# Attention with a top-2 expert layer on one core: results added in DRAM, own staging tiles, and the projections of four chunks moved beside the scores

**Profile.** How to read it: one execution, slowest core, us unless ns; L and a number is a source line. 1 busy time by engine, 2 the same in 40 slices (tenths; PEclk the granted TensorE clock), 3 DMA queues, 4 the chain that set the end, 5 groups by cost and what they waited for, 6 DMA issues and landing times.

```text
span 1031.3 us, 17126 instructions
## 1 busy us (share of the span) xinstructions
PE 906.4 (88%) x5469; PEld 411.0 (40%) x5469; DVE 684.9 (66%) x807; ACT 680.3 (66%) x1452; POOL 419.3 (41%) x639
## 2 busy tenths in 40 slices
PE   6275598994879999999999999999999999999870
PEld 5142233331434454444444454444444544333220
DVE  6145588883377767777777767777777677888100
ACT  2040356773448877888877887778887788787630
POOL 8454004774153222323222222222232223288786
PEclk8595558996569999999999999999999999999875
DMA  4359301233222223333333332333332222133234
GB/s 125 92 154 278 126 22 48 74 108 105 64 58 62 82 71 97 82 84 84 83 104 84 83 84 84 83 84 86 83 84 86 79 80 72 47 38 38 34 53 85
DMA packets 99354, 86.84 MB, mean 84 GB/s; under 512 B 13496, under 2 KB 86848, under 8 KB 99264
## 3 DMA queue, kind: packets, MB, share of 16 engines
q1 hardware_dynamic: 85968, 72.21, 25.2%
q0 software_dynamic: 12560, 13.39, 5.9%
q10 hardware_dynamic: 736, 0.14, 0.1%
HBM read 58.68 MB, written 26.49 MB: 83 GB/s over the span
## 4 chain that ended last, share of the span: by engine, by line
PE 67%; POOL 10%; issue 7%; ACT 6%; DVE 5%; DMA 2%; SPq 2%; POOLq 0%; ACTq 0%; DVEq 0%
PE ps L896 21%; PE ps L879 20%; PE ps L868 9%; PE ps L933 7%; POOL slots L385 6%; ACT probs L499 5%; PE ps L919 5%; POOL x_sb L423 3%; PE ps L909 2%; POOL probs L361 1%; DVE maxima L736 1%; PE ps L923 1%; DMA qk<-m_rows 1%; DVE m_parts L746 1%; DVE attn L759 1%
## 5 line engine op out<-in xcount | busy, mean ns | idle before, releaser
L736 DVE TENSOR_REDUCE maxima<-ps 128x1 f32<-128x1024 f32 x512 | 610.4, 1221 | 251.7 <-PE ps L879 250.7
L499 ACT ACTIVATE probs<-ps 128x512 f32<-128x512 f32 x1024 | 538.9, 604 | 150.8 <-PE ps L868 150.6
L868 PE MATMUL ps<-qk 36*128 36x512 f32 x1024 | 399.0, 475 | 31.0 <-DMA qk<-m_rows 18.7
L879 PE MATMUL ps<-qk 34*128 34x512 f32 x1024 | 356.9, 457 | 31.6 <-issue 22.6
L896 PE MATMUL ps<-probs,v_all 128*9 128x512 f32 x2048 | 286.9, 635 | 0.0
L879 PEld LDWEIGHTS ps<-qk 34*128 34x128 f32 x1024 | 166.1, 197 | 254.7 <-DVE maxima L736 135.2
L403 POOL TENSOR_TENSOR gxu<-gu 128x256 f32<-128x256 f32 x72 | 52.5, 730 | 419.8 <-ACT gu L535 419.8
L868 PEld LDWEIGHTS ps<-qk 36*128 36x128 f32 x1024 | 171.6, 194 | 112.1 <-ACT probs L499 85.1
L423 POOL DMA_INDIRECT x_sb<-results,slot x64 | 99.2, 1549 | 34.1 <-issue 18.0
L385 POOL DMA_INDIRECT slots<-x_sb,slot x64 | 61.4, 960 | 89.2 <-DVE x_sb L730 70.0
L933 PE MATMUL ps<-xg_T,gu_w 128*128 128x128 f32 x576 | 83.6, 290 | 0.1
(11 more groups left out here) (124 smaller groups left out, 463.0 us busy)
## 6 DMA issues: line engine op xcount, KB each, us to landing
gu_w<-L_ffn_w_gate SPq DMA_DIRECT2D x72, 128.0 KB, 2.1
gu_w<-L_ffn_w_up SPq DMA_DIRECT2D x72, 128.0 KB, 2.2
dn_w<-L_ffn_w_down SPq DMA_DIRECT2D x72, 128.0 KB, 2.1
qk<-q_parts SPq DMA_DIRECT2D x128, 64.0 KB, 2.7
qk<-k_parts SPq DMA_DIRECT2D x128, 64.0 KB, 2.7
k_parts<-probs SPq DMA_DIRECT2D x24, 256.0 KB, 3.2
slots<-y_acc POOLq DMA_DIRECT2D x9, 528.0 KB, 11.4
xg<-slots SPq DMA_DIRECT2D x72, 66.0 KB, 2.1
```

Of the source, the lines that this page charges most:

```text
L499: act.activation(probs[:, u % NPB, q, h, :], ps[:, s_bank(j), :], ACT.Exp).then_inc(s_read, 1)
L736: dve.tensor_reduce(maxima[:, p % 2, qt, h:h + 1], ps[:, x_bank(i):x_bank(i) + 2, :].rearrange("p a k -> p (a k)"), AX.X, ALU.max, negate= ...
L868: pe.matmul(ps[:, bank, :], t[r, 1, kt * P:(kt + 1) * P], t[r, 0, q * CH:(q + 1) * CH], start=True, stop=True).then_inc(s_filled, 1)
L879: mm = pe.matmul(ps[:, x_bank(i) + k, :], t[r, 0, qt * P:(qt + 1) * P], t[r, 1, k * CH:(k + 1) * CH], start=True, stop=True)
```

**Old kernel.**

- time, median of 3 runs: 1033.23 us (1033.08 to 1034.17)
- time of the profiled execution: 1033.09 us
- its span in the profile: 1031.3 us
- PE busy: 906.4 us, 88%
- DVE, ACT, POOL busy: 684.9, 680.3, 419.3 us
- mean granted TensorE clock: 0.894
- moved by DMA: 86.84 MB

**Computes.**

```python
x = L0_attn_inputs                       # (4, 1024, 128)
xn = _layernorm(x)
# attention: 16 heads of 8 columns
q, k, v = split_heads(xn @ Wq + bq), split_heads(xn @ Wk + bk), split_heads(xn @ Wv + bv)
weights = softmax(einsum('bhqd,bhkd->bhqk', q, k) / sqrt(8))
attn = einsum('bhqk,bhkd->bhqd', weights, v)  # heads joined, then @ Wo + bo
# experts: 8, each token takes the two with the largest logits
topk_vals, topk_idx = top_k(xn @ router_w.T, 2)
g = sigmoid(topk_vals); g = g / (g.sum(-1) + 1e-10)
for e in range(8):
    h = silu(xn @ w_gate[e]) * (xn @ w_up[e])          # 256 hidden
    out = out + ge[:, None] * (h @ w_down[e])
return x + attn + out
```

**Change tried.** Results are added in DRAM: `acc`, a copy of x with 128 spare rows ahead of it, takes each tile's result by one indirect DMA of POOL that adds (`add_result`), 72 in all, each waiting for the one before. Each row of a slot carries its token's number as a 133rd column (XW is E + 5); empty slots point to the spare rows. The 64 gathers, the store of results, the second load of x and POOL's bias addition go; SP loads the four batches of `acc` behind the last add, and DVE adds bias and attention (`sum_batch`, units 252 to 255).

Staging tiles have memory of their own, and ACT's wait at unit 0 goes. Chunks 2 to 7 are normalised by ACT, the low parts of chunks 0, 1 and 4 to 7 are made by DVE, and POOL makes those of chunks 2 and 3, behind the stores of zeros. Projections go through the three shared PSUM banks as numbered jobs ("turn", "q", "k", "v"), with the logits apart ("lg"). Transposes and logits of all chunks stand in units -11 to -6, projections of chunks 2 and 3 in units -11 to -8, and those of chunks 4 to 7 at units 4, 12, 20 and 28. SP loads pairs 0 to 2 behind the stores of chunks 0 and 1, and stores the other chunks inside the unit loop. Routing starts at unit -4. Clusters start at unit 44 and stand 2.75 units apart.

```diff
-XW = E + 4
+XW = E + 5
-FF0 = 38
+FF0 = 44
-    return FF0 + 5 * c // 2
+    return FF0 + 11 * c // 4
...
-TURN_AT = {c - 2 - LX: c for c in range(2, NC)}
-PROJECT_AT = {c - 1 - LX: c for c in range(2, NC)}
-UPPER_AT = {c - LX: c for c in range(2, NC)}
-ROUTE_AT = {r: r for r in range(12)}
-RANKS_AT = 4
+REST = range(2, NC)
+LATE = range(4, NC)
+
+CHUNK_AT = {}
+for _c in REST:
+    _q = 8 * (_c - 2) + 3 if _c not in LATE else 4 * (LX + 4 + 8 * (_c - 4)) + 1
+    _gap = 2 if _c not in LATE else 1
+    for _job, _step in (("turn", 4 * (_c - 2)), ("lg", 4 * (_c - 2) + 2), ("q", _q), ("k", _q + _gap), ("v", _q + 2 * _gap)):
+        CHUNK_AT.setdefault((_step // 4 - LX, _step % 4), []).append((_job, _c))
+UPPER_AT = {u: c for (u, n), jobs in CHUNK_AT.items() for job, c in jobs if job == "k"}
+LOGITS_AT = NC - 2 - LX
+ROUTE_AT = {r - 4: r for r in range(12)}
+SUM_AT = {U - 4 + b: b for b in range(B)}
+RANKS_AT = 0
...
-        results_dram = dram("results", [TILES * P, E], F32)
+        acc_dram = dram("acc", [P + T, E], F32)
...
-        stage = probs[:, :, :, :, :].rearrange("p n a h q -> p (n a h q)")
-        qk_st = stage[:, 0:2048].rearrange("p (s z t) -> p s z t", s=2, z=2)
...
+        qk_st, hi_st, lo_st = (sb(n, [P, 2, 2, CH]) for n in ("qk_st", "hi_st", "lo_st"))
...
             store_parts(0)
             store_parts(1)
-            load_pair(0)
-            for c in range(2, NC):
-                store_parts(c)
-                if c % 2 == 1:
-                    load_pair(c // 2)
+            for p in range(NQ - 1):
+                load_pair(p)
             for u in UNITS:
-                if u >= KT and u % KT == 0 and u // KT + NQ - 1 < NP:
+                if u - 1 in UPPER_AT:
+                    store_parts(UPPER_AT[u - 1])
+                if u >= 0 and u % KT == 0 and u // KT + NQ - 1 < NP:
                     load_pair(u // KT + NQ - 1)
+                if u == 4:
+                    sp.dma_start(acc_dram[P:P + T, :], x.rearrange("b s e -> (b s) e")).then_inc(acc_set, 16)
+                    sp.dma_start(acc_dram[0:P, :], x[0, 0:P, :]).then_inc(acc_set, 16)
...
-                    sp.dma_start(x_sb[:, :, 0:E], x_t).then_inc(base_in, 16)
...
-                        store_result(c - 2)
...
+            sp.wait_ge(added, 16 * TILES)
+            for b in range(B):
+                sp.dma_start(x_sb[:, b * n:(b + 1) * n, 0:E],
+                             acc_dram[P + b * S:P + (b + 1) * S, :].rearrange("(m p) e -> p m e", p=P)).then_inc(acc_in[b], 16)
...
-            norm(2)
-            norm(3)
-            for c in range(NC):
-                lower(c)
-                if c + 4 < NC:
-                    norm(c + 4)
             pieces = slots_dram.rearrange("(a p c) e -> a p (c e)", p=P, c=8)
+            pool.wait_ge(qk_in[0], LOADS)
             pool.wait_ge(zeros_ready, 1)
             for k in range(TILES // 8):
                 pool.dma_start(pieces[k], zeros).then_inc(zeros_stored, 16)
+            for c in range(2, LATE[0]):
+                lower(c)
...
+                pool.tensor_scalar(ids[:, s:s + 1], xg[:, s, E + 4:E + 5], rows_f[:, 0:1], None, ALU.max).then_inc(gate_step, 1)
...
+            def add_result(t):
+                pool.wait_ge(s_read, s_full("rows", t + 2))
+                if t == 0:
+                    pool.wait_ge(acc_set, 32)
+                else:
+                    pool.wait_ge(added, 16 * t)
+                pool.indirect_dma_start(out=acc_dram, out_offset=bass.IndirectOffsetOnAxis(ap=ids[:, t % 4:t % 4 + 1], axis=0),
+                                        in_=result[:, t % 3, :], in_offset=None, compute_op=ALU.add).then_inc(added, 16)
+
             for t in range(TILES):
                 gate_of(t)
-                if t == 2:
-                    pool.wait_ge(base_in, 16)
-                    pool.tensor_tensor(x_sb[:, :, 0:E], x_sb[:, :, 0:E], bo_row[:, :].rearrange("p (a e) -> p a e", a=1)
-                                       .broadcast_to([P, NT, E]), ALU.add).then_inc(base_ready, 1)
                 hidden(t)
...
+                if t >= 1:
+                    add_result(t - 1)
+            add_result(TILES - 1)
...
+            def norm(c):
+                if c == REST[0]:
+                    act.wait_ge(rstd_ready, 2)
+                for j in range(TPC):
+                    n = c * TPC + j
+                    act.activation(x_sb[:, n, 0:E], x_sb[:, n, 0:E], ACT.Identity, scale=mom[:, 1, n:n + 1],
+                                   bias=mom[:, 5, n:n + 1]).then_inc(xn_rest, 1)
...
-                if u == 0:
-                    for c in range(NC):
-                        act.wait_ge(parts_stored[c], 80)
...
+                    if c < 2 or c in LATE:
+                        dve.wait_ge(hi_ready, 2 * c + z + 1)
+                        dve.tensor_tensor(lo_st[:, s, z, :], qk_st[:, s, z, :], hi_st[:, s, z, :], ALU.subtract).then_inc(lo_ready, 1)
...
+            def sum_batch(b):
+                n = slice(b * NT // B, (b + 1) * NT // B)
+                dve.wait_ge(acc_in[b], 16)
+                if b == 0:
+                    dve.wait_ge(bo_ready, 1)
+                dve.tensor_tensor(x_sb[:, n, 0:E], x_sb[:, n, 0:E],
+                                  bo_row[:, :].rearrange("p (a e) -> p a e", a=1).broadcast_to([P, NT // B, E]), ALU.add).then_inc(sum_step, 1)
...
+            def project(job, c, weights):
+                pe.wait_ge(s_read, s_full("turn", c))
+                bank = s_room(S_NO[job, c])
+                pe.matmul(ps[:, bank, :], weights[:, :], xnT[:, c, :], start=True, stop=True).then_inc(s_filled, 1)
```

More of the change, by code:

```diff
@@ L382, in _ @@
             pool.wait_ge(rows_ready, 4)
+            pool.wait_ge(id_ready, 3)
             for k in range(2):
@@ L480, in _, with take_chunk_job @@
+            def take_chunk_job(job, c):
+                if job == "turn":
+                    take_turn(c)
+                    if c + 1 < NC:
+                        norm(c + 1)
+                if job == "q":
+                    take_q(c)
+                if job == "k":
+                    take_k(c)
+                if job == "v":
+                    take_v(c)
             root(0)
             act.wait_ge(rw_T, 1)
-            act.activation(wvr[:, E:E + NE], ps[:, 7, 0:NE], ACT.Copy).then_inc(rw_ready, 1)
+            act.activation(rw_cols[:, :], ps[:, 7, 0:NE], ACT.Copy).then_inc(rw_ready, 1)
@@ L483, in _ @@
             act.wait_ge(const_step, NE + 2)
-            keep(0)
-            keep(1)
-            take_chunk(0)
+            take_turn(0)
+            take_turn(1)
+            take_q(0)
+            take_k(0)
+            take_v(0)
+            take_q(1)
+            take_k(1)
+            take_v(1)
             root(1)
-            take_chunk(1)
+            norm(2)
             def gate_exp():
@@ L562, in _ @@
                 for n, (_, _, h, q) in enumerate(STEPS):
+                    for job in CHUNK_AT.get((u, n), ()):
+                        take_chunk_job(*job)
                     if n == 2 and u in CL_AT:
@@ new lines, in turn_norm, with project_v @@
+                bank = s_room(S_NO["turn", c])
+                for j in range(TPC):
+                    mm = pe.transpose(ps[:, bank, j * P:(j + 1) * P], x_sb[:, c * TPC + j, 0:E], ident[:, :])
+                mm.then_inc(s_filled, 1)
+            def project(job, c, weights):
+                pe.wait_ge(s_read, s_full("turn", c))
+                bank = s_room(S_NO[job, c])
+                pe.matmul(ps[:, bank, :], weights[:, :], xnT[:, c, :], start=True, stop=True).then_inc(s_filled, 1)
+            def project_v(c):
+                bank = s_room(S_NO["v", c])
+                for j in range(TPC):
+                    mm = pe.matmul(ps[:, bank, j * E:(j + 1) * E], xnT[:, c, j * P:(j + 1) * P], wv[:, :], start=True, stop=True)
+                mm.then_inc(s_filled, 1)
@@ new lines, in logits, with chunk_job @@
+            def logits(c):
+                pe.wait_ge(s_read, s_full("turn", c))
+                for n in range(c * TPC, (c + 1) * TPC):
+                    mm = pe.matmul(ps[:, 7, n * NE:(n + 1) * NE], xnT[:, c, (n - c * TPC) * P:(n - c * TPC + 1) * P], rw_cols[:, :],
+                                   start=True, stop=True)
+                mm.then_inc(lg_ps, 1)
+            def chunk_job(job, c):
+                if job == "turn":
+                    turn_norm(c)
+                if job == "lg":
+                    logits(c)
+                if job == "q":
+                    project("q", c, wq)
+                if job == "k":
+                    project("k", c, wk)
+                if job == "v":
+                    project_v(c)
@@ L830, in _ @@
             pe.wait_ge(proj_in, 48)
+            project("q", 0, wq)
+            project("k", 0, wk)
+            project_v(0)
+            project("q", 1, wq)
+            project("k", 1, wk)
+            project_v(1)
             pe.wait_ge(rw_ready, 1)
-            project(0)
+            logits(0)
```

(1 more changed line is left out.)

199 lines of the change are left out of this document (79 added, 120 removed).

**After the run.** The edit saved 4.1% of the run time.

| | before | changed |
|---|---|---|
| time, median | 1033.7 us (1033.08 to 1035.72) | 993.95 us (981.83 to 996.2, 4 runs) |
| ratio | | 0.9588 [0.9509, 0.9668] |
| profiled execution: time, span | 1033.09, 1031.3 us | 996.2, 994.5 us |
| mean granted clock | 0.894 | 0.888 |

The sign was right and the size was not: 40 us were gained, 87 forecast, and the time lies outside the range.

The account below looks back on a forecast made before the run. PE was taken to bound the middle, with waits in four places outside it. Terms -11 - 27 + 2 + 10 - 42 + 5 - 23.7 = -87 gave span 944.5, time 946 us, range 925 to 975.

Parts of the forecast that it names:

- Start: Up to the first maxima product: low parts on DVE and normalising on ACT bring it from 44.26 to 33 us, -11.
- Units -11 to -1: Units before the first score: own staging and fewer projections there turn 68.4 us into 41, -27.
- PE at full clock: Units -11 to -1: assumed for PE's costs, transposes 0.66, maxima 0.73, projection 1.02, values 1.26, logits 0.6 us.
- Units 0 to 11: First score units: 50 us become 52, +2, with the clock rising at chunk 4's work in unit 4.
- Units 12 to 37: Chunks 5, 6 and 7 beside the scores: 3.3 us of PE each on its full queue, +10.
- DVE's four parts, 2.0 us beside 2.45, stay under PE's 6: Units 12 to 37: DVE's added parts for late chunks fit within PE's time in that unit.
- Units 38 to 50: First expert tiles: the stall, its cold clock and the held mask go, 79 us become 37, -42.
- The middle: Tiles 2.75 units apart, PE's work the same sum, only three more tiles behind unit 50: +5.
- Tail: End of the kernel: the 64 gathers go and the last sum follows PE's last product, 29.3 us become 5.6, -23.7.
- the adds: Rival: adds into DRAM, each waiting for the one before, set the pace if landing exceeds 7.1 us; chance 0.06.
- The early part gives back its gain: Rival: zeros or late routing delay the maxima's row or the scatters, about 965 us; chance 0.15.
- The clock is up when scores start: Rival: chunk 4 costs 3, not 6, and units 0 to 7 only DVE's 4, some 6 us less, 940; chance 0.10.

Follow-up runs that it names:

- e11: e8 with 5 rather than 2 idle products at the end of each of units -11 to -7 and none in -6; 939.63 us.
- e6: e2 with one added VectorE delay in unit 21, four products of 0.7 us each on a scratch tile that nothing reads; 972.89 us.
- e2: Changed kernel with VectorE's four parts of each late chunk done one per unit, in the fourth to seventh unit after its projections; 967.13 us.
- e10: e2 with the experts' tiles starting at unit 38, as in the kernel before, not 44; 965.83 us.
- e8: e2 with idle products around the third chunk's transposes, in units -11 to -6 and 5 to 7, and from unit 246 on; 950.92 us.
- e9: e2 with each result added twice to the sums in DRAM, the second time behind the landing of the first; 970.64 us.
- e3: Changed kernel with chunks 4 to 7 projected ahead of the scores like chunks 2 and 3; 1029.69, 1030.11, 1030.66 us, and 967.12 in one run.

**Why the prediction failed, by its steps.**

- *Start*, -11: -9. The last store of keys stands at 24.43 us, the first product at 35.16. Two us of size, the mechanism held.
- *Units -11 to -1*, -27: -8. The step that failed is "PE at full clock": these 42.4 us ran at half. With the clock held, e11's five units less their dummies are 20.6 us where the sum had 19.9 (5.3 + 4.3 + 3.3 + 4.3 + 2.7). Eight logits, taken at 0.6, measured 1.0 at full clock and 1.9 at half. The term of units -4 to -1, DVE with 4 us each, was right (18.3 us for the last five).
- *Units 0 to 11*, +2: +4. The clock did rise at chunk 4, as I let it (second projection 1.12 us at 114.81), but was down again at 124 behind the 2.33 us wait. That the sum came out is luck: units 0 to 7 took 36.4 us (95.9 to 132.3) where I had 41, and units 8 to 11 took 17.6 at half clock where I had 11.
- *Units 12 to 37*, +10: +35. "DVE's four parts, 2.0 us beside 2.45, stay under PE's 6" is the second step that failed. As a sum it holds; as an order it doesn't: DVE idles while PE projects and does the parts afterwards. "There is a second bank" was true and covered all but 1.2 to 2.3 us, and I took what was left for nothing. By e6 such a wait costs four to five times its length, and by e2 the three of chunks 5 to 7 cost 26 us, about this step's whole miss of 25.
- *Units 38 to 50*, -42: 37.1 us against 37. Right, and for its reason (e10).
- *The middle*, +5: +9. From unit 46 to 242 it is within 2 us; most of the rest lies at the end, where the clock is 0.58 behind 946 us and PE waits for ACT eleven times, 3.9 us in all. The kernel before ended like that too (0.64 to 0.71 from 970 to 1000 us), so most of the 10.5 us that e8 gains there were no part of the forecast.
- *Tail*, -23.7: -26. It ends 3.3 us behind PE. Each half of the last sum now follows its own projection (0.69 us), where I had both in a row, and from the last sum to the end it is 2.6 us, where I had kept 4.7; why that is shorter I have not tested.

Sum of the misses: 2 + 20 + 2 + 25 + 0 + 4 - 2 = 51, against 994.5 - 944.5 = 50.

Of the rivals, the adds are refuted (landing 3.5 us; e9). "The early part gives back its gain" had nearly this loss in its stage, but not for its reason: the row of maxima left at 87.13 us, right behind its transpose at 86.40, and nothing waited for stores or zeros. "The clock is up when scores start" was wrong the other way. The rival that was missing is that the clock, once raised, falls again; the 45 us at half clock in the earlier trace rows were a hint, since scores, maxima and values had not raised it there. On "SBUF — State Buffer" of the Trainium skill, section "SBUF: two separate sides", which I weighed and did not follow: beside a running scatter a low part took up to 0.77 us instead of 0.69, so for these instructions the trace shows no hold of anything like a scatter's 0.96 us.

Open: why the same program's clock rises at a turned output in one run and not in another (e3 at 967 or 1030 us, the changed kernel at 982 or 996). I tested what raises it reliably, not what decides it there.

**What to carry to other kernels.**

Where PE is the bound and its clock can halve, price a wait not by its length but by the stretch until some work raises the clock again; here 1.5 us cost 6 to 8, and three such places 26. Compare engines in their order within a step and not only by sums over it, and spread work that feeds a later consumer over several steps. When a forecast assumes full clock, look for what holds it there; if nothing does, work that is moved, or even idle products, can pay for itself.

**What the hardware showed that I had not expected.**

- PE busy for 160.00 of 160 us at a granted clock of 0.50 (e3), the products in it being maxima, scores, values and the transposes of four pairs' outputs.
- Waits of 1.47 and 1.49 us on PE, each followed by half clock within 1.2 us of the next product (changed kernel, e6); at the end of the changed kernel three waits of 0.51, 0.32 and 0.51 us stood before the fall at 946.9.
- 25 idle products of 128 rows in five units, 5.4 us of work, with 40 more in the waits ahead of the first maxima, and the stretch from the first maxima to the first score got 11.5 us shorter (e11 against the changed kernel).
- Two adds per tile into DRAM, each waiting for the landing before, within 4 us of one per tile.
